# A causal attention with eight head pairs: the stacks of pairs 4 to 7 are filled as a range of their own, once the first pair's maxima rows are placed

## The chip, the cores and the metric

The kernel runs on the 8 cores of one Trainium2 chip. Every core runs the same program on its own input; no core waits for another. A run's time is the device time of the slowest core in microseconds, and the median of the runs is what is compared. One of the executions was recorded by the hardware profiler. All rows below are from core 7, the slowest of that execution, unless another core is named.

## The reference, cut to what matters

The model is a sequence of 2048 tokens with 128 channels through four residual blocks. The change lies in the third, a causal softmax attention with 16 heads of 8 channels:

```python
qkv = layernorm(x) @ W_qkv + b_qkv            # 2048 x 384
q, k, v = split(qkv)                          # each 16 heads x 2048 x 8
scores = einsum('bhqd,bhkd->bhqk', q, k) * 8 ** -0.5
scores = where(key <= query, scores, -inf)
out = softmax(scores) @ v                     # per head
x = x + out @ W_o + b_o
```

Ahead of it come a recurrent block and a mixture of experts, behind it six layers of windowed attention with feed-forward blocks. Each core gives 256 of the 2048 output tokens. It therefore needs the attention's outputs for the last 512 tokens of its own input only, against all 2048 keys.

## The kernel before, in words

**Stacks.** The scores are made by bf16 matmuls that are as exact as float32 ones. Each float32 value of q and k is split in three bf16 parts (`q_parts`, `k_parts`), and six products of parts (`PRODUCTS`) are summed over the contraction: 6 x 8 = 48 rows, a row for padding, and three rows for the negated maximum of each query. So each head has a stack of 52 rows in `k_all` (2048 columns) and `q_all` (512 columns); the two heads of a pair lie at partitions 0 and 64, the eight pairs beside each other in the free dimension. The 48 rows are filled by DMAs from `k_parts` and `q_parts`, inside the chip's memory (`fill`, line 587). One DMA writes 8 partitions, for one product, one half, and one range of pairs.

**Ranges of pairs.** `PAIR_RANGES` has two: pairs 0 and 1, and pairs 2 to 7. The first range is filled in the projection block (`causal_projections`): 12 DMAs of keys by SP, 6 of queries by POOL and 6 by ACT. The second is filled in the attention block (`causal_attention`, lines 758 to 768) by SP alone: 12 DMAs of keys, then 12 of queries, as soon as the first range is in place. The columns of the projection's weights are laid out on the host in the order that `PAIR_RANGES` gives, so that each fill reads neighbouring partitions.

**Maxima.** For each pair PE scores 512 queries against the keys in 32 pieces (line 794) into PSUM, and DVE takes the maximum of each piece (line 927). When all 32 are done, DVE reduces them, splits the result in three bf16 parts (lines 933 to 944), PE turns it (line 805), DVE copies it to `max_rows` (line 952), and two small DMAs put it into the three maxima rows of `q_all` (`place_maxima`, line 755). Pair 0's are issued by ACT and counted by `first_max_placed`; the other pairs' by POOL, counted by `max_placed`.

**Weights and values.** For each pair 16 steps follow, one for each 128 keys, numbered g = 0 to 127 over all pairs. A step is a filler matmul (`keep_busy`, line 810), two matmuls that give score less maximum (line 823), an Exp on ACT (line 915) and, each second step, four matmuls with the values (line 845). Before step 16n the PE waits for pair n's maxima rows (line 818).

**Order.** Every engine's order is written out by hand. PE and DVE make 44 pieces of maxima (all of pair 0, 12 of pair 1) ahead of step 0, then two pieces with each step. So piece 64, the first of pair 2, comes in step 10, and piece 128, the first of pair 4, in step 42.

Of the kernel before, what the change touches and what calls it, by code (L numbers as in the profile page):

```python
# [28 lines left out]
HEADS, DH = 16, 64  # L29
# [37 lines left out]
PRODUCTS = ((0, 0), (1, 0), (2, 0), (0, 1), (1, 1), (0, 2))  # L67
# [2 lines left out]

PAD_ROW, MAX_ROW, ROWS = KPROD, KPROD + 1, KPROD + 4

FIRST_PAIRS = 2
BUSY = 256
PAIR_RANGES = ((0, FIRST_PAIRS), (FIRST_PAIRS, HEADS // 2))
V_COLS = 32

CONSTS = (("ident", P), ("ones_mean", P), ("centre", P), ("ones_head", P), ("pair_sum", 2), ("causal", 2 * P), ("iota8", 8),
# [504 lines left out]
def fill(engine, to, parts, i, part, half, which, semaphore):  # L583

    p0, p1 = PAIR_RANGES[which]
    at, rows = 64 * half + i * D_C, slice(64 * half + p0 * D_C, 64 * half + p1 * D_C)
    engine.dma_start(to[at:at + D_C, p0:p1, :], parts[rows, part, :]).then_inc(semaphore, 16)


def fill_keys(engine, r, sem, i, half, which):  # L590

    fill(engine, r.k_all, r.k_parts, i, PRODUCTS[i][1], half, which, sem.keys_stacked[which])


def fill_queries(engine, r, sem, i, half, which):
    fill(engine, r.q_all, r.q_parts, i, PRODUCTS[i][0], half, which, sem.queries_stacked[which])


FILLS = 16 * 2 * len(PRODUCTS)
# [92 lines left out]
def causal_attention(nc, r, sem):  # L692
# [7 lines left out]
    NM, NSTEP = len(MAXES), TILES  # L700
# [48 lines left out]
    with nc.Block() as block:  # L749
# [8 lines left out]
        @block.sync  # L758
        def _(sp):
            sp.wait_ge(sem.keys_stacked[0], FILLS)  # L760
            sp.wait_ge(sem.queries_stacked[0], FILLS // 2)
            sp.wait_ge(sem.upper_queries_stacked, FILLS // 2)
            for i in range(len(PRODUCTS)):
                for half in range(2):
                    fill_keys(sp, r, sem, i, half, 1)
            for i in range(len(PRODUCTS)):
                for half in range(2):
                    fill_queries(sp, r, sem, i, half, 1)

        @block.gpsimd  # L770
        def _(pool):
# [9 lines left out]
        def _(pe):  # L781
            slot = 0

            def maxima(k):
                m, (half, qt, kb) = k // NM, MAXES[k % NM]
                keys = max_keys(qt, kb)
                bank = slot_bank(slot)
                rows = slice(64 * half, 64 * half + MAX_ROW)

                wait(pe, sem.slot_taken, taken_for(slot + 1 - half))  # L790
                if 4 <= slot < 7:
                    pe.wait_ge(sem.v_taken, slot - 3)
                diag = kb == BLOCKS - 1
                mm = pe.matmul(bank[:, 0:keys], r.q_all[rows, m, qt * P:(qt + 1) * P], r.k_all[rows, m, kb * BT:kb * BT + keys],  # L794
                               start=True, stop=not diag, skip_group_check=True)
                if diag:
                    mm = pe.matmul(bank[:, keys - P:keys], r.ident_bf[:, :], r.causal_bf[:, 0, :], start=False, stop=True, skip_group_check=True)
                mm.then_inc(sem.slot_filled, 1)

            def turn_maxima(m):  # L800

                pe.wait_ge(sem.max_split, 4 * m + 4)

                pe.wait_ge(sem.slot_taken, taken_for(slot))
                pe.matmul(turned_max(slot_bank(slot)), r.max_parts[:, :], r.ident_bf[:, :], start=True, stop=True, skip_group_check=True
                          ).then_inc(sem.slot_filled, 1)
# [53 lines left out]
            k = 0  # L860

            def more_maxima(upto):

                nonlocal k, slot
                while k < upto:
                    if k == NM * FIRST_PAIRS:
                        for s in (sem.keys_stacked[1], sem.queries_stacked[1]):
                            pe.wait_ge(s, FILLS)
                    maxima(k)
                    k += 1  # L870
                    slot += 1
                    if k % NM == TURN and k > NM:
                        turn_maxima(k // NM - 1)
                        slot += 1

            pe.wait_ge(sem.keys_stacked[0], FILLS)
            for s in (sem.queries_stacked[0], sem.upper_queries_stacked):
                pe.wait_ge(s, FILLS // 2)
            more_maxima(NM + LEAD)
            for g in range(LAST + 4):  # L880
                if g < LAST:
                    weights(g)
                more_maxima(maxima_by(g))
                if g == LAST_TURN:
                    turn_maxima(PAIRS - 1)
                    slot += 1
                if g >= 3 and g % 2 == 1:
                    values((g - 3) // 2) if (g - 3) // 2 < PAIRS * NTILE else None
                if g >= NSTEP + 4 and g % NSTEP == 4:
                    turn_outputs(g // NSTEP - 1)  # L890
                    slot += 1
# [686 lines left out]
def semaphores(nc, ctx):  # L1578
    sem = Record()
# [136 lines left out]
    sem.x_loaded = [ctx.enter_context(nc.semaphore(f"x_loaded{i}")) for i in range(2)]  # L1716
    sem.k_part_ready = [ctx.enter_context(nc.semaphore(f"k_part_ready{i}")) for i in range(3)]
    sem.swapped = [ctx.enter_context(nc.semaphore(f"swapped{i}")) for i in range(2)]
    sem.keys_stacked = [ctx.enter_context(nc.semaphore(f"keys_stacked{m}")) for m in range(2)]
    sem.queries_stacked = [ctx.enter_context(nc.semaphore(f"queries_stacked{m}")) for m in range(2)]  # L1720
    sem.wD_loaded = [ctx.enter_context(nc.semaphore(f"wD_loaded{i}")) for i in range(2)]
    sem.v_copied = [ctx.enter_context(nc.semaphore(f"v_copied{e}")) for e in ("_act", "_dve")]
    return sem
# [47 lines left out]
def program(nc, ins, out):  # L1771
    ctx = ExitStack()
    with ctx:
        r = Record()
        sem = semaphores(nc, ctx)

        def sb(name, shape, dt=fp32, within=None):
# [278 lines left out]
def laid_out(inputs):  # L2056

    import numpy as np
    d = {}
    rows = [(2 * p + half) * D_C + e for half in range(2) for p0, p1 in PAIR_RANGES for e in range(D_C) for p in range(p0, p1)]  # L2060
    w, b = inputs['L1_attn_W_qkv'], inputs['L1_attn_b_qkv']
# [46 lines left out]
```

## Time and profile before

| | us |
|---|---|
| median of 3 runs | 975.03 |
| lowest, highest | 974.35, 977.66 |
| the profiled execution's own time | 980.28 |
| its span on core 7, the slowest | 977.4 |
| spans of the other cores | 958.2 to 974.2 |

| core 7, busy in the span | us | share |
|---|---|---|
| PE | 790.5 | 81% |
| DVE | 630.8 | 65% |
| ACT | 533.8 | 55% |
| POOL | 207.3 | 21% |

The causal attention runs from about 204 us to 440 us of the span. A span runs from a core's first to its last instruction. In the rows below, idle time stands in brackets ahead of an instruction, with the instruction or transfer that ended it; PEclk is the granted share of TensorE's full clock of 2.4 GHz; PEld is the load of a matmul's stationary operand; an engine's name with a q (SPq, ACTq) is its sequencer.

### The profile page before, as it was taken

The page shows a single profiled execution, that of the slowest core. Times are in us where ns is not written, and L with a number is a line of the kernel's source. Part 1 is how long each engine was busy: PE and PEld are TensorE (multiplying, and loading weights), DVE is VectorE, ACT ScalarE, POOL GpSimd, SP SyncE. Part 2 cuts the span into 40 slices and gives each one's busy share as a digit, 9 for nine tenths or more (in the row PEclk, how much of TensorE's full clock was granted, in tenths as well). Part 3 has the DMA queues.
Part 4 walks back from the last instruction along what each step waited for, and adds up shares of the span by engine and source line. Part 5 has one row for each costly group of instructions (what it writes and reads, how often), then busy time and mean ns, then how long its engine had stood idle before and what let it go on. Part 6 is the DMA issues. An engine that isn't in the chain of part 4 may idle for free. (4 is left out here: it accounts for less than half of the span.)

```text
span 977.4 us, 18332 instructions; the slowest of 8 cores (958.2 to 977.4 us)
## 1 busy us (share of the span) xinstructions
PE 790.5 (81%) x6391; PEld 436.0 (45%) x6391; DVE 630.8 (65%) x1630; ACT 533.8 (55%) x1514; POOL 207.3 (21%) x255
## 2 busy tenths in 40 slices
PE   2667787662999999996898889898888989889977
PEld 1356322320232333333455545554554665566566
DVE  4997799764777777713775566466747646745662
ACT  2311566400555555573785577566746756845772
POOL 0100100100120000000562055205504522620340
PEclk9778899665899999997999989999999899987895
DMA  4100050045100000000520152025206204301210
GB/s 116 35 1 1 10 155 0 16 64 62 23 1 1 2 2 1 2 1 16 169 63 21 61 137 49 11 72 121 51 2 166 66 2 128 79 15 26 50 27 6
DMA packets 31365, 44.63 MB, mean 46 GB/s; under 512 B 6995, under 2 KB 27062, under 8 KB 30374
## 3 DMA queue, kind: packets, MB, share of 16 engines
q1 hardware_dynamic: 29100, 42.72, 18.3%
q8 instruction: 51, 0.84, 0.3%
q10 hardware_dynamic: 1470, 0.57, 0.3%
q14 instruction: 40, 0.33, 0.1%
q0 software_dynamic: 704, 0.18, 0.1%
HBM read 20.48 MB, written 0.13 MB: 21 GB/s over the span
## 5 line engine op out<-in xcount | busy, mean ns | idle before, releaser
L927 DVE TENSOR_REDUCE part_max<-psum 128x1 f32<-128x512 f32 (+3 forms) x256 | 148.4, 633 | 58.2 <-PE psum L794 55.8
L915 ACT ACTIVATE weights<-psum 128x936 f32<-128x936 f32 (+3 forms) x128 | 109.4, 884 | 100.2 <-PE psum L823 76.7
L1298 ACT ACTIVATE probs<-psum,neg_max,q_scale 128x86 f32<-128x86 f32 (+5 forms) x320 | 130.1, 424 | 44.8 <-DVE neg_max L1380 44.8
L1351 DVE TENSOR_TENSOR products<-psum,tabs 128x464 f32<-128x464 f32 (+5 forms) x192 | 89.3, 525 | 47.8 <-ACT sq_k L1268 30.1
L1436 POOL TENSOR_TENSOR probs<-probs,inv_sums 128x344 f32<-128x344 f32 (+5 forms) x96 | 63.6, 663 | 106.6 <-DVE inv_sums L1389 64.8
L794 PE MATMUL psum<-k_all,q_all 49*128 49x512 bf16 (+3 forms) x256 | 62.3, 406 | 26.6 <-DVE part_max L927 20.5
L1139 PE MATMUL psum<-ys,w_qk 128*128 128x464 f32 (+5 forms) x192 | 76.3, 523 | 8.8 <-PEq L1467 6.5
L1216 PE MATMUL psum<-turned_sb,v_win 86*64 86x54 f32 (+5 forms) x1280 | 56.9, 232 | 29.8 <-DVE turned_sb L1397 29.5
L1151 PE MATMUL psum<-w_v,ys 128*86 128x512 f32 (+5 forms) x160 | 77.9, 611 | 0.0
L1397 DVE COPY turned_sb<-psum 86x512 f32<-86x512 f32 (+5 forms) x96 | 56.8, 592 | 30.2 <-PE psum L1201 30.0
L1201 PE MATMUL psum<-ident,probs 128*86 128x128 f32 (+5 forms) x320 | 57.1, 295 | 15.2 <-ACT v_win L1259 10.5
L1216 PEld LDWEIGHTS psum<-turned_sb,v_win 86*64 86x64 f32 (+5 forms) x1280 | 50.6, 144 | 41.6 <-DVE turned_sb L1397 40.2
L1428 POOL TENSOR_TENSOR k_sum<-products,swapped 128x464 f32<-128x464 f32 (+5 forms) x48 | 47.2, 983 | 97.6 <-DMA swapped<-products 73.3
L1298 ACT ACTIVATION_READ_ACCUMULATOR probs<-psum,neg_max,q_scale 128x1 f32 x320 | 66.0, 206 | 0.0
L845 PE MATMUL psum<-weights,v_flat 128*32 128x468 f32 (+3 forms) x512 | 61.2, 541 | 1.9 <-ACT acc_sb L902 1.9
L1201 PEld LDWEIGHTS psum<-ident,probs 128*86 128x86 f32 (+5 forms) x320 | 35.3, 141 | 40.7 <-issue 30.9
L755 POOL DMA_DIRECT2D q_all<-max_rows x14 | 7.7, 552 | 213.3 <-DVE max_rows L952 213.0
L1389 DVE RECIPROCAL inv_sums<-sums 128x3 f32<-128x3 f32 (+1 forms) x96 | 16.1, 171 | 49.9 <-ACT probs L1298 49.7
L810 PEld LDWEIGHTS psum<-mask_bf,ident_bf 128*128 128x128 bf16 x128 | 12.9, 101 | 78.9 <-issue 37.1
L1307 ACT COPY attn<-psum 128x432 f32<-128x432 f32 (+11 forms) x54 | 24.7, 457 | 42.1 <-PE psum L1216 42.1
L810 PE MATMUL psum<-mask_bf,ident_bf 128*128 128x256 bf16 x128 | 36.6, 286 | 13.3 <-DMA q_all<-max_rows 12.9
L823 PE MATMUL psum<-q_all,k_all 52*128 52x468 bf16 (+3 forms) x256 | 46.4, 359 | 0.0
(240 smaller groups left out, 1512.1 us busy)
## 6 DMA issues: line engine op xcount, KB each, us to landing
w_qk<-in_w_qk SPq DMA_DIRECT2D x6, 1024.0 KB
swapped<-products SPq DMA_DIRECT2D x32, 116.0 KB, 2.3
swapped<-products SPq DMA_DIRECT2D x32, 108.0 KB, 2.3
swapped<-products SPq DMA_DIRECT2D x32, 98.0 KB, 2.2
w_v<-in_w_v SPq DMA_DIRECT2D x6, 512.0 KB
wo<-in_w_out SPq DMA_DIRECT2D x6, 512.0 KB
swapped<-products SPq DMA_DIRECT2D x32, 90.5 KB, 2.2
swapped<-products SPq DMA_DIRECT2D x32, 81.5 KB, 2.2
```

The source lines that it names most:

```text
L794: mm = pe.matmul(bank[:, 0:keys], r.q_all[rows, m, qt * P:(qt + 1) * P], r.k_all[rows, m, kb * BT:kb * BT + keys], start=True, stop=not di ...
L845: mm = pe.matmul(acc[32 * strip:32 * strip + V_COLS, q0:BT], r.v_flat[:, v0:v0 + V_COLS], r.weights[:, kt % 4, half, q0:BT], start=kt0 == ...
L915: act.activation(r.weights[:, g % 4, :, q0:BT], r.pairs[g % 2][:, :, q0:BT], ACT.Exp).then_inc(sem.exp_done, 1)
L927: dve.tensor_reduce(r.part_max[:, half, qt, kb:kb + 1], slot_bank(slot)[:, 0:max_keys(qt, kb)], AX.X, ALU.max).then_inc(sem.slot_taken, 1)
L1139: pe.matmul(bank[:, 0:WIN - x0], r.w_qk[s][:, i, u * P:(u + 1) * P], r.ys[:, x0:WIN], start=True, stop=True).then_inc(sem.projected, 1)
L1151: pe.matmul(v_bank(j)[0:kc, :], r.ys[:, first:first + kc], r.w_v[s][:, half * BT:(half + 1) * BT], start=True, stop=True).then_inc(sem.v_m ...
L1201: mm = pe.transpose(t_ps[0:kc, g * P:(g + 1) * P], r.probs[:, n % 3, part, g * kc:(g + 1) * kc], r.ident[:, :])
L1216: mm = pe.matmul(o_ps[64 * part:64 * part + 64, c * qc:(c + 1) * qc], r.v_win[0:kc, c, head * DH:(head + 1) * DH], r.turned_sb[0:kc, part, ...
L1298: e = act.activation(r.probs[:, n % 3, part, g * kc:(g + 1) * kc], s_ps[part][:, g * kc:(g + 1) * kc], ACT.Exp, bias=r.neg_max[:, n % 2, i ...
L1351: dve.tensor_tensor(r.products[:, n % 2, j, x0:WIN], bank[:, 0:WIN - x0], r.tabs[:, s, j, x0:WIN], ALU.mult).then_inc(sem.multiplied, 1)
L1397: dve.tensor_copy(r.turned_sb[0:kc, part, 0:cols], t_ps[0:kc, 0:cols]).then_inc(sem.turned_copied, 1)
L1436: pool.tensor_tensor(probs, probs, r.inv_sums[:, n % 2, of_head(part)].unsqueeze(2).to_broadcast([P, lay.pairs, kc]), ALU.mult).then_inc(s ...
```

## The change

`PAIR_RANGES` gets three entries: pairs 0 and 1, pairs 2 and 3, pairs 4 to 7. In the attention block SP issues the 24 fills of pairs 2 and 3 at the point where it issued the old second range. Then it waits for `first_max_placed` to reach 32 (both DMAs of pair 0's maxima rows landed), and issues the 24 fills of pairs 4 to 7. PE waits for the second range before piece 64, as before, and for the third before piece 128. The bytes filled are the same; the 24 transfers of pairs 2 to 7 become 48 smaller ones.

```diff
-FIRST_PAIRS = 2
+FIRST_PAIRS, NEXT_PAIRS = 2, 4
 BUSY = 256
-PAIR_RANGES = ((0, FIRST_PAIRS), (FIRST_PAIRS, HEADS // 2))
+PAIR_RANGES = ((0, FIRST_PAIRS), (FIRST_PAIRS, NEXT_PAIRS), (NEXT_PAIRS, HEADS // 2))
@@ causal_attention, SP
-            for i in range(len(PRODUCTS)):
-                for half in range(2):
-                    fill_keys(sp, r, sem, i, half, 1)
-            for i in range(len(PRODUCTS)):
-                for half in range(2):
-                    fill_queries(sp, r, sem, i, half, 1)
+            for which in (1, 2):
+                if which == 2:
+                    sp.wait_ge(sem.first_max_placed, 32)
+                for i in range(len(PRODUCTS)):
+                    for half in range(2):
+                        fill_keys(sp, r, sem, i, half, which)
+                for i in range(len(PRODUCTS)):
+                    for half in range(2):
+                        fill_queries(sp, r, sem, i, half, which)
@@ causal_attention, PE, more_maxima
-                    if k == NM * FIRST_PAIRS:
-                        for s in (sem.keys_stacked[1], sem.queries_stacked[1]):
-                            pe.wait_ge(s, FILLS)
+                    for which in (1, 2):
+                        if k == NM * PAIR_RANGES[which][0]:
+                            pe.wait_ge(sem.keys_stacked[which], FILLS)
+                            pe.wait_ge(sem.queries_stacked[which], FILLS)
@@ the semaphores keys_stacked and queries_stacked: range(2) becomes range(3)
```

SP's order in the attention block, before; `8x6x2048` is 8 partitions, 6 pairs, 2048 keys:

```order
L758 UNCONDITIONAL_BRANCH [waits barrier_Pool_Activation_PE_DVE_SP_release]
L587 DMA k_all<-k_parts 8x6x2048 [waits upper_queries_stacked,queries_stacked0,keys_stacked0]
L587 DMA k_all<-k_parts 8x6x2048 x11
L587 DMA q_all<-q_parts 8x6x512 x12
L749 UNCONDITIONAL_BRANCH
```

and of the changed kernel:

```order
L758 UNCONDITIONAL_BRANCH [waits barrier_Pool_Activation_PE_DVE_SP_release]
L587 DMA k_all<-k_parts 8x2x2048 [waits upper_queries_stacked,queries_stacked0,keys_stacked0]
L587 DMA k_all<-k_parts 8x2x2048 x11
L587 DMA q_all<-q_parts 8x2x512 x12
L587 DMA k_all<-k_parts 8x4x2048 [waits first_max_placed]
L587 DMA k_all<-k_parts 8x4x2048 x11
L587 DMA q_all<-q_parts 8x4x512 x12
L749 UNCONDITIONAL_BRANCH
```

One run of 24 fills has become two, with the wait for pair 0's maxima rows between them.

PE's order around step 42 of the changed kernel, whose lines lie three further down than before (`L797` is the piece of maxima, 794 before; `L813` the filler that opens a step, 810 before; `L826` the scores, `L848` the values):

```order
L848 MATMUL psum<-weights,v_flat 32x468 [waits exp_done]
L848 MATMUL psum<-weights,v_flat 32x468 x3
L813 MATMUL psum<-mask_bf,ident_bf 128x256 [waits exp_done]
L826 MATMUL psum<-q_all,k_all 128x468 x2
L797 MATMUL psum<-k_all,q_all 128x512 [waits slot_taken,queries_stacked2,keys_stacked2]
L797 MATMUL psum<-k_all,q_all 128x512 [waits slot_taken]
L813 MATMUL psum<-mask_bf,ident_bf 128x256 [waits exp_done]
```

The matmuls of PE and their sequence are those of before; the first piece of pair 4 now has the third range's semaphores among its waits, where before it had `slot_taken` alone.

## Rows read from the trace of the kernel before

**Rows 1.** the page, the span in 40 slices of 24.4 us.

```profile
PE   2667787662999999996898889898888989889977
...
DMA  4100050045100000000520152025206204301210
```

**Rows 2.** waits, core 7, 200 to 260 us: total, times, longest.

```profile
DVE part_max L927 <- PE psum L794: 21.9, 8, 13.0
ACT weights L915 <- PE psum L823: 21.5, 7, 15.1
...
PE psum L810 <- DMA q_all<-max_rows: 12.9, 1, 12.9
```

**Rows 3.** timeline: start us, length us, engine, line; around the idle stretch.

```profile
230.21 0.61 PE L794 MATMUL psum<-k_all,q_all 49*128 49x512 bf16 x2 [0.79 <-DVE part_max L927]
243.76 0.39 PE L810 MATMUL psum<-mask_bf,ident_bf 128*128 128x256 bf16 x1 [12.94 <-DMA q_all<-max_rows]
...
226.70 1.57 ACTq L755 DMA_DIRECT2D q_all<-max_rows  x2
...
229.46 2.68 DVE L927 TENSOR_REDUCE part_max<-psum 128x1 f32<-128x512 f32 x4 [0.26 <-PE psum L794]
245.12 1.29 DVE L927 TENSOR_REDUCE part_max<-psum 128x1 f32<-128x512 f32 x2 [12.98 <-PE psum L794]
```

**Rows 4.** timeline of SP: its DMA issues in the attention block.

```profile
204.57 9.58 SPq L587 DMA_DIRECT2D k_all<-k_parts  x12
214.19 21.96 SPq L587 DMA_DIRECT2D q_all<-q_parts  x12
```

**Rows 5.** line L587, 190 to 199 us: landings of five query fills that POOL issued.

```profile
DMA to landing us min/median/max: 2.6/3.0/4.7
```

**Rows 6.** DMA queues, 204.5 to 245.2 us: packets, MB, share.

```profile
q1 hardware_dynamic: 853, 2.52, 49.7%
```

**Rows 7.** DMA queues, 245.2 to 250.4 us, in 40 slices.

```profile
GB/s 71 118 126 118 95 110 126 110 103 134 102 110 110 134 87 110 134 110 95 150 95 110 110 126 95 110 134 95 63 40 24 24 8 0 0 0 0 0 0 0
```

**Rows 8.** DMA queues, 228.3 to 237 us: every queue that moved a packet.

```profile
q1 hardware_dynamic: 155, 0.55, 51.8%
q14 instruction: 1, 0.01, 0.7%
```

**Rows 9.** DMA queues, 237 to 244 us.

```profile
q10 hardware_dynamic: 30, 0.01, 1.2%
```

**Rows 10.** line L755, 260 to 270 us: the second pair's rows.

```profile
L755 POOL DMA_DIRECT2D q_all<-max_rows x2: 555/566/578, 265.3 to 265.9; - x2
...
DMA to landing us min/median/max: 1.7/1.7/1.7
```

**Rows 11.** timeline of PE: the steps' first matmuls, L810.

```profile
246.82 0.42 PE L810 MATMUL psum<-mask_bf,ident_bf 128*128 128x256 bf16 x1
...
251.21 0.39 PE L810 MATMUL psum<-mask_bf,ident_bf 128*128 128x256 bf16 x1
...
255.07 0.28 PE L810 MATMUL psum<-mask_bf,ident_bf 128*128 128x256 bf16 x1
...
257.91 0.28 PE L810 MATMUL psum<-mask_bf,ident_bf 128*128 128x256 bf16 x1
...
271.17 0.28 PE L810 MATMUL psum<-mask_bf,ident_bf 128*128 128x256 bf16 x1
```

**Rows 12.** windows of core 7: busy by engine, PEclk, DMA share, GB/s.

```profile
231.00:243.70 12.70, 0.00 (x0) 0.00 (x0) 1.14 (x2) 0.00 (x0) 0.00 (x0) 0.50 0.52 64
243.70:252.40 8.70, 8.64 (x35) 1.78 (x35) 4.71 (x8) 4.05 (x5) 0.00 (x0) 0.50 0.35 66
```

**Rows 13.** the same of core 0, from its restart.

```profile
252.20:268.70 16.50, 16.50 (x68) 3.34 (x68) 9.57 (x16) 7.60 (x8) 0.00 (x0) 0.50 0.17 37
```

**Rows 14.** waits of core 0, 200 to 262 us.

```profile
PE psum L810 <- DMA q_all<-max_rows: 12.5, 1, 12.5
```

**Rows 15.** waits, 262 to 977 us, those that a DMA ended.

```profile
POOL k_sum L1428 <- DMA swapped<-products: 73.3, 11, 9.6
```

More of the change, by code:

```diff
@@ L1718, in semaphores @@
     sem.swapped = [ctx.enter_context(nc.semaphore(f"swapped{i}")) for i in range(2)]
-    sem.keys_stacked = [ctx.enter_context(nc.semaphore(f"keys_stacked{m}")) for m in range(2)]
-    sem.queries_stacked = [ctx.enter_context(nc.semaphore(f"queries_stacked{m}")) for m in range(2)]
+    sem.keys_stacked = [ctx.enter_context(nc.semaphore(f"keys_stacked{m}")) for m in range(3)]
+    sem.queries_stacked = [ctx.enter_context(nc.semaphore(f"queries_stacked{m}")) for m in range(3)]
     sem.wD_loaded = [ctx.enter_context(nc.semaphore(f"wD_loaded{i}")) for i in range(2)]
```

## The prediction

> **What bounds the kernel now.** I start at the page's slices [rows 1]. The causal attention is slices 8 to 17. In the tenth slice (220 to 244 us) PE stands at 2 tenths between 6 and 6, while the DMA share is 5: engines idle and transfers running at once. The waits of that stretch [rows 2] name the reason. PE sat 12.9 us in one piece ahead of line 810 until the transfer `q_all<-max_rows` was there, DVE 13.0 us and ACT 15.1 us in one piece for PE. The timeline [rows 3] gives the place. PE's last piece of maxima starts at 230.21 and ends at 230.82; the filler that opens step 0 starts at 243.76, after 12.94 us of idle. Yet ACT had issued the two small transfers at 226.70, over by 228.27. So they took until about 243.7 to land, 15.4 us after their issue, where the same two transfers of pair 1, at a time with nothing else on the DMA engines, land in 1.7 us [rows 10].
>
> What runs meanwhile is SP's second range. SP issues 12 fills of keys and 12 of queries from 204.57 on [rows 4]: 12 x 192 KB and 12 x 48 KB, 2.88 MB in units of 1024. Its queue, q1, moves 2.52 MB in 40.7 us, 62 GB/s, with half of the DMA engines' time in use [rows 6], and goes on to about 249.6, the slice in which the flow ends [rows 7]. From 228.3 to 237, nearly 9 us, ACT's queue q10 moved no packet at all; q1 moved 155 [rows 8]. Then q10's 30 packets went between 237 and 244 [rows 9]. Pair 0's rows stood behind fills that nobody needs before step 10. Outside this stretch no DMA holds up PE, DVE or ACT: the waits to the end of the span that a DMA ended are POOL's in the windowed layers, with the largest 73.3 us over 11 times [rows 15].
>
> **The change part by part.**
>
> *Range 1 (pairs 2 and 3), from 204.57 as before.* 12 x 64 KB and 12 x 16 KB are 0.98 MB; at 62 GB/s, 15.8 us. SP's issue rate may set the time instead: 12 key fills went out in 9.58 us [rows 4], so 24 take about 19. It is over by about 224, and landed by 226, before ACT's issue at 226.70. PE asks for it in step 10, some 17 us after step 0, so that wait costs nothing.
>
> *Pair 0's rows.* With the engines empty they land about 1.7 us after the second issue, near 229.5. The nearest bad case is 4.7 us, the slowest of POOL's query fills issued beside the first range [rows 5], which is 232 and costs 1.4 us. I take no wait: PE gets to step 0 at 230.82. This removes the whole 12.94 us. What is late next there is nothing: DVE ends its last piece at 232.14 (229.46 + 2.68) and before took up the next at 245.12, 12.98 later [rows 3], so its own chain moves by the same amount.
>
> *Range 2 (pairs 4 to 7).* SP's wait ends near 229.6 and nothing is queued behind it on SP but the fills. 12 x 128 KB of keys, 1.57 MB, take 25.4 us at 62 GB/s; 12 x 32 KB of queries, 0.39 MB, take 3.7 us at the 100 to 110 GB/s of [rows 7]. With 1 us to start, keys run until about 256 and queries until about 260. PE wants them in step 42. From step 6 to step 8 takes 2.84 us [rows 11], so step 42 is about 60 us behind step 0, at 291 or later. SP has 48 issues in the block instead of 24, and nothing else to do in it.
>
> *Pair 1's rows, a collision that was not there before.* POOL issues them at 265.3 and 265.9 and they land 1.7 us later [rows 10]; step 16, which waits for them, starts at 271.17 [rows 11]. Moved forward by 12.94 these are 252.4, 252.9 and 258.2. Then range 2 is still under way. From below: they pass as if alone, land at 254.6 and cost nothing. From above: they go behind all of range 2, land at about 260.6, and step 16 is late by 2.4 us. In between: q10's packets did not stand behind the whole backlog, but behind about 9 us of q1's, 155 packets [rows 8]. At 253.5 about 2.5 us of keys are left, some 40 packets of 4 KB, and then queries in packets of 1 KB. Behind 155 packets that is 257.5 or so, and no stall; behind the same number of bytes (0.55 MB) it is the end of range 2. I take 1.0 us.
>
> On this the Trainium skill has a rule that speaks for the lower end. DMA: Bandwidth & Descriptors, section "Queues, rings and completion order", says that each DMA engine goes round the queues that have work and changes after a packet. By it pair 1's rows would pass in a turn or two, the stall would be 0, and the sum 12.9. The trace does not agree for pair 0's rows: 155 packets of q1 and none of q10 in 8.7 us [rows 8]. The same page, under "Why a DMA increments its semaphore by 16 and not by 1", has the number of engines of a transfer from the slowest dimensions of its two sides; 8 partitions make 8 of 16, and the share of 49.7% [rows 6] agrees. All fills of the changed kernel keep 8 partitions as their outer dimension.
>
> *The clock.* PE's granted clock is 0.50 (1.2 GHz) in the idle stretch and for 8.7 us after the restart [rows 12]; on core 0 for 16.5 us [rows 13]. At this level two steps with values take 4.39 us (246.82 to 251.21), at full clock 2.84 [rows 11]: 0.35 us lost for each us. Without the idle stretch the rise could come earlier, at best at once (8.7 x 0.35 = 3.0 us gained), or as late as core 0's (7.8 x 0.35 = 2.7 us lost). Most of a gain would be taken back, since range 2's end does not move with PE: step 16 would ask earlier for rows that come no earlier. I count 0.
>
> *The sum.* 12.9 - 1.0 = 11.9 us. On core 0 the idle stretch was 12.5 us [rows 14], so that other cores gain nearly the same, and the slowest stays about what it was. Against the profiled execution's own 980.28 that is 968.4. This execution lies 5.25 above the median of the three runs, and I move the median by the same amount: 975.03 - 11.9 = 963.1 us.
>
> **The rivals.**
>
> *A. No collision.* Pair 1's rows pass between the fills, or the clock rises sooner, and the gain is 12.9 to 14: 961 to 962.1. For it: POOL's own small fills beside the first range landed in 3.0 us in the median [rows 5]. Against: these had only a short backlog ahead of them, and pair 0's rows waited 15.4 us.
>
> *B. Behind all fills.* The rows wait for range 2's end, or range 2 runs slower than 62 GB/s, and core 0's late clock is the slowest core's. Stall 2.4 us, and up to 2.7 more: gain 10.5 down to 7.8, 964.5 to 967.2. For it: pair 0's rows landed only 6 us before the last query fill.
>
> *C. Nothing is gained.* The stretch would only move: if pair 0's rows are late for a reason other than q1's fills, PE waits at step 0 as before, 975. Against it are the 1.7 us of [rows 10] and that q10 moved only as the key fills thinned out.
>
> *D. Slower.* One mechanism: pair 1's rows are held by range 2 so long that step 16 starts later than the 271.17 of before. It decides from a landing later than that, so range 2 would have to run on until about 271, 41 us for 1.97 MB, 48 GB/s instead of 62. Were it held at 35 GB/s (56 us, 286), the kernel would be 15 us slower at this place, 990. The steady 62 GB/s of 40 us [rows 6], while PE and DVE were at work, speaks against it.
>
> **How the numbers follow.** My forecast, a gain of 11 to 12.9 us (962.1 to 964), has 0.50; A 0.20; B 0.22; C 0.04; D 0.02; 0.02 is left for a small gain between B and C. A measurement of this kernel can tell 0.3%, 2.9 us, from no change; before's own runs span 3.3 us. A, B and the forecast are all faster by more than that: 0.94 with a share of the remainder; within 0.3% 0.04; slower 0.02. The range takes in A to 961 and B to 967, and the spread of a median of runs, about 1 us: 960.0 to 967.5.
>
> **What would show it.** In the changed kernel's profile: ACT's two transfers issued near 226.7 and the first filler of line 813 near 230.9 without a DMA wait ahead of it (if an idle stretch stays, range 1 was not over or C holds). SP's third block of issues begins near 229.6. Pair 1's rows are issued by POOL near 252.4; the step that waits for them should begin between 258.2 and 260.6, with at most 2.4 us of idle ahead of it, released by `q_all<-max_rows`. That line tells the forecast from A and B. No wait of PE for `k_all<-k_parts` in steps 10 or 42. The end of the attention, and so the span, moves forward by the same 12 us. The prediction is wrong if range 2's transfers last beyond 262, if the half clock lasts much longer than 9 us after step 0, or if later stages give back what this one gained.

## The result: 0.6% faster, half of what was forecast

| | median, us | lowest, highest | runs |
|---|---|---|---|
| before | 980.36 | 973.45, 1013.57 | 22 |
| changed | 974.54 | 968.22, 983.45 | 22 |

The ratio of the changed kernel to the one before is 0.9942, with a 95% interval of 0.9921 to 0.9963: 5.7 us less, and not the 11.9 forecast. The table and its medians have all 22 executions of each; this ratio and those below leave out the executions in which the cores of one die ran longer at a lower granted clock. The kernel before, too, had a median 5.3 us higher in its 22 runs than in the three shown ahead of the prediction. So 974.5 stands against the forecast 963.1 by 11.4 us, of which 5.3 are the starting point and 6.1 the missing gain.

The profiled execution of the changed kernel took 976.76 us; core 0 is the slowest of it, with a span of 974.2. Its page, the PE and the DMA slices (24.4 us each), beside [rows 1]:

```profile
PE   2667798566799999996988889888889889878987
...
DMA  4100040032500000000531072105205204210210
```

The tenth slice, which stood at 2 for PE (between 6 and 9, not between 6 and 6 as the prediction has it), is now at 6. But the eleventh, which stood at 9 for PE and 1 for DMA, has 7 and 5: something new waits there. The waits of core 0 from 225 to 320 us (us in total, times, longest), beside [rows 2]:

```profile
ACT weights L919 <- PE psum L826: 37.9, 24, 6.1
...
DVE part_max L931 <- PE psum L797: 24.9, 20, 5.0
...
PE psum L813 <- DMA q_all<-max_rows: 4.1, 1, 4.1
```

One wait of PE for `q_all<-max_rows` is left, 4.1 us, and its place is another. The timeline of PE and of SP's and POOL's issues, beside [rows 3, 4, 10] (start, length, in brackets the idle time ahead and its releaser):

```profile
235.70 0.61 PE L797 MATMUL psum<-k_all,q_all 49*128 49x512 bf16 x2 [0.78 <-DVE part_max L931]
236.24 0.40 PE L813 MATMUL psum<-mask_bf,ident_bf 128*128 128x256 bf16 x1
...
267.59 0.37 PE L813 MATMUL psum<-mask_bf,ident_bf 128*128 128x256 bf16 x1 [4.08 <-DMA q_all<-max_rows]
```

```profile
218.99 8.46 SPq L587 DMA_DIRECT2D q_all<-q_parts  x12
234.86 8.46 SPq L587 DMA_DIRECT2D k_all<-k_parts  x12
243.36 8.46 SPq L587 DMA_DIRECT2D q_all<-q_parts  x12
```

```profile
257.55 1.13 POOL L755 DMA_DIRECT2D q_all<-max_rows  x2 [57.12 <-DVE max_rows L956]
```

Step 0's filler (line 813, 810 before) starts at 236.24, right behind the last piece of maxima at 235.70. The first piece of maxima starts at 210.1, so that step 0 comes 26.2 us behind it, as on every core; before it was 39.2 on core 7, and 38.7 to 39.2 on the eight cores. The idle time ahead of step 0 (12.94 us in [rows 3], 12.5 to 12.9 on the eight cores) is gone on every core. SP's third block of issues starts at 234.86, as soon as pair 0's rows are there. POOL issues pair 1's rows at 257.55 and 258.12. Step 16 should have started at 263.5, but starts at 267.59, 4.08 us late. The landings and the queues of this stretch:

```profile
L755 POOL DMA_DIRECT2D q_all<-max_rows x2: 555/566/578, 257.5 to 258.1; - x2
...
DMA to landing us min/median/max: 2.3/5.8/9.3
```

```profile
GB/s 0 80 110 50 95 45 60 60 70 50 75 45 80 40 70 55 70 75 50 40 80 50 70 70 50 75 45 55 65 70 70 51 55 71 92 89 83 85 3 0
...
q1 hardware_dynamic: 960, 1.97, 49.0%
...
q0 software_dynamic: 64, 0.01, 0.3%
```

q0, on which POOL's transfers run, in the queues from 262.8 to 267.5 us:

```profile
q0 software_dynamic: 32, 0.01, 1.7%
```

The second of the two transfers took 9.3 us where it took 1.7 before [rows 10], and landed at 267.46. The last query fill of pairs 4 to 7 landed at 267.25: q1's flow ends in the last slice but two. The 2.3 us that the view gives the first transfer are not the landing of its bytes. Both transfers count on one semaphore, 32 increments in all, and 2.3 us is when the 16th came. Of their 64 packets on q0, 32 went at once, between 258.8 and 259.4, and none of these was larger than 16 bytes. The other 32, with all six packets of 1 KB, which are the 6 KB of both transfers, went from 265.7 to 266.0, beside q1's last packets. So both rows came out only with the end of range 2; it was so on all eight cores.

Then a second loss follows. The windows of core 0 (busy by engine, PEclk, DMA share, GB/s), beside [rows 12]: the idle stretch, what follows, and a later pair for comparison.

```profile
263.50:264.70 1.20, 0.02 (x2) 0.00 (x0) 0.45 (x1) 0.00 (x0) 1.20 (x1) 1.00 0.59 85
264.70:288.60 23.90, 21.01 (x90) 5.59 (x90) 10.16 (x19) 8.39 (x10) 0.29 (x1) 0.50 0.03 4
288.60:301.00 12.40, 11.27 (x80) 3.52 (x79) 9.74 (x22) 5.99 (x8) 1.14 (x2) 1.00 0.01 2
301.00:327.10 26.10, 23.93 (x172) 7.95 (x170) 19.98 (x41) 14.06 (x17) 1.08 (x2) 1.00 0.01 1
```

1.2 us after PE fell idle its granted clock went to 0.50 and stayed there for 23.9 us. A pair's 16 steps take 26.05 us at full clock (the last row, and each pair of before but the first). Steps 16 to 32 took 33.4 here. On the eight cores:

| core | idle ahead of step 16, us | half clock after it, us | steps 16 to 32, us | attention, us |
|---|---|---|---|---|
| 0 | 4.08 | 23.9 | 33.4 | 234.1 |
| 1 | 2.69 | 10.2 | 28.8 | 228.3 |
| 2 | 2.00 | 10.2 | 29.1 | 234.3 |
| 3 | 2.86 | 10.2 | 28.7 | 228.4 |
| 4 | 4.24 | 17.1 | 31.9 | 232.6 |
| 5 | 3.01 | 10.2 | 28.6 | 228.1 |
| 6 | 4.23 | 17.1 | 31.8 | 232.5 |
| 7 | 2.71 | 10.2 | 28.8 | 228.4 |

(Attention: from the first piece of maxima to the last step's filler. On core 2 the clock rose late after step 0, so that its step 16 was due later and waited less, and it had one more stretch at half clock, of 10.2 us, near the end.) Before, the attention took 235.2 to 235.8 us on seven cores and 237.9 on core 0. In the mean it is now 230.8 instead of 235.9: 5.0 us, near the 5.7 that the times show.

### The profile page after: what moved, and what is told of

The parts are those of the page before. It is cut to its first block and busy times, and to the rows that moved or that the text cites. A ratio compares the mean times of both kernels' runs of the same rounds, so it can differ in the third digit from the quotient of the medians.

```text
span 974.2 us, 18357 instructions; the slowest of 8 cores (958.7 to 974.2 us)
## 1 busy us (share of the span) xinstructions
PE 798.9 (82%) x6391; PEld 433.8 (45%) x6391; DVE 630.5 (65%) x1630; ACT 533.9 (55%) x1514; POOL 207.1 (21%) x255
## 5 line engine op out<-in xcount | busy, mean ns | idle before, releaser
L797 PE MATMUL psum<-k_all,q_all 49*128 49x512 bf16 (+3 forms) x256 | 64.4, 420 | 26.4 <-DVE part_max L931 19.6
L1401 DVE COPY turned_sb<-psum 86x512 f32<-86x512 f32 (+5 forms) x96 | 56.7, 591 | 29.0 <-PE psum L1205 28.7
L848 PE MATMUL psum<-weights,v_flat 128*32 128x468 f32 (+3 forms) x512 | 64.0, 563 | 1.7 <-ACT acc_sb L906 1.7
L755 POOL DMA_DIRECT2D q_all<-max_rows x14 | 7.7, 552 | 212.2 <-DVE max_rows L956 211.9
L826 PE MATMUL psum<-q_all,k_all 52*128 52x468 bf16 (+3 forms) x256 | 48.0, 372 | 0.0
L514 PE MATMUL psum<-wexp,hT 128*128 128x512 f32 x64 | 41.6, 735 | 5.5 <-ACT scaled_exp L578 5.5
L813 PEld LDWEIGHTS psum<-mask_bf,ident_bf 128*128 128x128 bf16 x128 | 13.1, 103 | 73.5 <-issue 47.4
```

Of the source, the lines that this page charges most:

```text
L848: mm = pe.matmul(acc[32 * strip:32 * strip + V_COLS, q0:BT], r.v_flat[:, v0:v0 + V_COLS], r.weights[:, kt % 4, half, q0:BT], start=kt0 == ...
L1401: dve.tensor_copy(r.turned_sb[0:kc, part, 0:cols], t_ps[0:kc, 0:cols]).then_inc(sem.turned_copied, 1)
```

## The experiments

**Four ranges.** Pairs 4 to 7 are filled in two halves, the second after pair 1's rows are placed.

```diff
-PAIR_RANGES = ((0, FIRST_PAIRS), (FIRST_PAIRS, NEXT_PAIRS), (NEXT_PAIRS, HEADS // 2))
+PAIR_RANGES = ((0, 2), (2, 4), (4, 6), (6, HEADS // 2))
-            for which in (1, 2):
+            for which in (1, 2, 3):
                 if which == 2:
                     sp.wait_ge(sem.first_max_placed, 32)
+                if which == 3:
+                    sp.wait_ge(sem.max_placed, 32)
```

> Range 2 (pairs 4 to 7) is cut again: pairs 4 and 5 are filled after pair 0's maxima rows are placed, pairs 6 and 7 after pair 1's. Theory (collision): in the changed kernel pair 1's rows, issued 21.4 us after step 0, stand behind all of range 2, which runs until 31 us after step 0; PE idles 2.7 to 4.1 us ahead of step 16, and that idle lets the granted clock fall for 10 to 24 us. Here range 2 is half as large and over by about 16 us after step 0, so step 16 has no wait for a DMA, step 0 to step 16 takes 27.5 us (31.4 and 30.2 in the changed kernel), steps 16 to 32 take 26.05 us at full clock, and the attention from its first piece of maxima to its last step takes 222.5 to 223.5 us on every core (235.8 before, 228.1 to 234.3 changed). The time is 12 us below before, ratio 0.987. Rival (clock): the clock falls about 28 us after step 0 whatever happens at step 16, since the long rest ahead of step 0 is gone; then steps 16 to 32 still take 28.6 to 33.4 us, and the ratio is 0.991. Rival (POOL): pair 1's rows are late for a reason of POOL's own; then the wait ahead of step 16 stays at 2.7 to 4.1 us.

Measured: ratio 0.9913 (0.9876 to 0.9951), median 971.27 in 7 runs. On seven cores the attention took 222.2 to 222.8 us, on one (late rise of the clock after step 0) 225.8. Pair 1's rows on core 4, and the windows of its steps 0 to 16 and 16 to 32:

```profile
L755 POOL DMA_DIRECT2D q_all<-max_rows x2: 555/566/578, 256.3 to 256.9; - x2
...
DMA to landing us min/median/max: 1.7/1.7/1.7
```

```profile
235.00:262.20 27.20, 25.48 (x155) 7.05 (x154) 20.60 (x41) 13.71 (x16) 5.78 (x6) 0.85 0.27 45
262.20:288.20 26.00, 23.83 (x171) 7.92 (x169) 19.87 (x41) 14.05 (x17) 2.68 (x4) 1.00 0.20 30
```

The rows land in 1.7 us again, no core waits at step 16, and the clock, once it has risen after step 0 (hence the 0.85 of the first window), stays at 1.00, although transfers run in both windows (27% and 20%). Steps 16 to 32 take 26.05 us on all eight cores. This refutes the clock rival and the POOL rival: with the queue empty, both losses are gone. It is the traces that decide it and not the time: the ratio expected was 0.987, the clock rival's 0.991, and 0.991 came. The attention gave 13.0 us, the time 8.5.

**No wait.** Three ranges, but SP's wait is taken out.

```diff
-                if which == 2:
-                    sp.wait_ge(sem.first_max_placed, 32)
```

> Three ranges as in the changed kernel, but SP does not wait for pair 0's maxima rows between the second and the third. If the wait is what brought the gain at step 0, PE idles there again for 10 to 13 us and the time is that of before within 3 us; step 16 has no wait, since all fills are over before it. If the cut into smaller transfers by itself let pair 0's rows through, the idle time is under 3 us.

Measured: 976.42 us in one run, within 3 us of before as expected; attention 232.4 to 232.9 us on seven cores, 236.0 on one. PE of core 1 at step 0:

```profile
240.78 0.39 PE L811 MATMUL psum<-mask_bf,ident_bf 128*128 128x256 bf16 x1 [10.00 <-DMA q_all<-max_rows]
```

The idle time is 9.8 to 10.3 us on the eight cores, and step 16 has no wait; SP's wait brings the first to nothing and brings in the second. The cut into smaller transfers by itself took 2.2 to 3.1 us off the way to step 0 (36.1 to 36.6 us instead of 38.7 to 39.2), a part that neither expectation had.

**Fillers ahead of the wait.** PE runs matmuls that nothing reads ahead of its wait for pair 1's rows.

```diff
+                if g == NSTEP:
+                    for _ in range(FILLERS):      # 18
+                        keep_busy(banks[2 * (g % 2)])
                 if kt == 0:
                     pe.wait_ge(*((sem.max_placed, 32 * n) if n > 0 else (sem.first_max_placed, 32)))
```

> The changed kernel with 18 more filler matmuls on PE ahead of its wait for pair 1's maxima rows (step 16), about 4 us of work at full clock that nothing reads. Transfers are the same. Theory (idle makes the clock fall): step 0 to step 16 takes 30 to 32 us as in the changed kernel, but PE is not idle in it, the clock stays at 1.0, steps 16 to 32 take 26.05 us instead of 28.6 to 33.4, and the time is 3 to 5 us below the changed kernel's (ratio to before 0.990). Rival (the clock falls for another reason, such as the long dense work after step 0): it falls near 28 us after step 0 all the same, steps 16 to 32 stay at 28.6 to 33.4 us and the ratio at 0.994.

Measured: ratio 0.9915 (0.9887 to 0.9943), median 970.89 in 12 runs. I had the size of the fillers wrong: one behind the other they take 0.109 us each, 2.0 us in all, so that an idle time was left, of two sizes. Core 0 and then core 1: the wait at step 16 (total, times, longest), and the windows of the idle time and of the 16 steps behind it.

```profile
PE psum L814 <- DMA q_all<-max_rows: 2.1, 1, 2.1
```

```profile
267.30:269.40 2.10, 0.02 (x1) 0.00 (x1) 0.00 (x0) 0.00 (x0) 0.00 (x0) 0.99 0.19 26
269.40:300.50 31.10, 29.80 (x165) 8.95 (x169) 19.01 (x38) 14.27 (x17) 1.14 (x2) 0.73 0.00 1
```

```profile
PE psum L814 <- DMA q_all<-max_rows: 1.0, 1, 1.0
```

```profile
258.00:259.00 1.00, 0.04 (x2) 0.01 (x1) 0.00 (x0) 0.00 (x0) 0.00 (x0) 1.00 0.00 0
259.00:285.10 26.10, 23.94 (x170) 7.97 (x170) 19.48 (x40) 14.06 (x17) 1.14 (x2) 1.00 0.00 1
```

On cores 1, 3, 5 and 7 the idle time was 0.6 to 1.0 us, and the clock stayed up. On cores 0, 2 and 4 it was 1.9 to 2.1 us, and the clock fell for 17.1 to 20.5 us. On core 6 it was 2.1 us and the clock did not fall. All cores had the same transfers in the same order; they ended some 1 us later on the even cores, as in the changed kernel.

**Forty fillers.** The same with 40 of them, 4.4 us.

```diff
-FILLERS = 18
+FILLERS = 40
```

> The changed kernel with 40 fillers of 0.107 us ahead of the wait at step 16 instead of the 18 tried before (which took 1.9 us and left 0.6 to 0.96 us of idle on four cores, whose clock stayed up, and 1.9 to 2.1 us on four, of which three fell). Now 4.3 us: no idle is left on any core. Theory (idle makes the clock fall): no core's clock falls, steps 16 to 32 take 26.05 us on all 8, attention 226 to 227 us on all, which is the stall alone. Ratio to before 0.990. Rival (another reason): the even cores fall again and stand at 232.

Measured: ratio 0.9954 (0.9918 to 0.999), median 973.39 in 12 runs. No idle time was left on any core and no clock fell behind step 0's rise; the attention took 226.7 to 227.0 us on seven cores, and 230.1 on core 0, where the clock rose 17.1 us after step 0. Core 4, steps 0 to 16 and the 16 behind the fillers:

```profile
230.90:257.90 27.00, 25.28 (x155) 7.03 (x153) 20.51 (x40) 13.71 (x16) 5.71 (x5) 0.86 0.54 64
262.20:288.30 26.10, 23.92 (x172) 7.95 (x170) 19.34 (x40) 14.05 (x17) 1.14 (x2) 1.00 0.00 1
```

The traces bear out the theory. The times do not show it: 0.990 was expected, outside the interval, and this ratio is no better than the changed kernel's own. Why 40 fillers came out slower than 18, with the shorter attention, stays open.

**Idle without fills.** Four ranges, but POOL scales its tables before it issues pair 1's rows, which makes them late.

```diff
             for m in range(1, PAIRS):
-                place_maxima(pool, m, sem.max_placed)
                 if m == 1:
                     pool.wait_ge(sem.base_loaded, 16)
+                    pool.wait_ge(sem.slot_taken, turned_slot[m] + 1)
                     scale_tables(pool, r, sem, 0)
+                place_maxima(pool, m, sem.max_placed)
```

> Four ranges (no transfer in flight ahead of step 16), but POOL scales its four tables (6.19 us) before it issues pair 1's maxima rows instead of after. The rows are issued about 27.8 us after step 0, land near 29.5, and PE idles 2 to 2.8 us ahead of step 16 with no fill anywhere near. Theory (a short idle of PE makes the clock fall, whatever caused it): the clock falls within 4 us of the idle on most cores, for 10 to 24 us, steps 16 to 32 take 28.6 to 33.4 us, attention 227 to 233 us. Rival (the fall needs the running transfers): steps 16 to 32 take 26.05 us and the attention 225.0 us, 2.5 above the four ranges alone.

Measured: ratio 0.9923 (0.988 to 0.9966), median 972.82 in 10 runs; attention 227.1 to 228.3 us. Core 0: PE at step 16, the queues from 247 to 258 us, and the windows of the idle time and of what follows.

```profile
258.76 0.27 PE L816 MATMUL psum<-mask_bf,ident_bf 128*128 128x256 bf16 x1 [2.47 <-DMA q_all<-max_rows]
```

```profile
q8 instruction: 1, 0.02, 0.7%
q0 software_dynamic: 32, 0.00, 0.3%
```

```profile
256.30:258.80 2.50, 0.04 (x1) 0.07 (x1) 0.41 (x1) 0.00 (x0) 1.23 (x3) 1.00 0.02 3
258.80:287.00 28.20, 26.48 (x169) 8.02 (x170) 19.63 (x40) 14.05 (x17) 1.08 (x2) 0.88 0.22 36
260.50:267.30 6.80, 6.80 (x33) 1.50 (x34) 3.79 (x7) 2.91 (x4) 0.00 (x0) 0.50 0.50 81
```

Every core idled 2.5 us, and on every core the clock fell, for 6.8 or 10.2 us (10 to 24 had been expected); steps 16 to 32 took 28.2 to 28.9 us. No fill ran ahead of the idle time or in it. The fills of pairs 6 and 7 ran right behind it; in the changed kernel nothing ran there. So what the falls have in common is PE's rest.

**Query fills later.** SP issues the query fills of pairs 4 to 7 only after pair 1's rows are placed; the key fills as in the changed kernel.

```diff
+                if which == 2:
+                    sp.wait_ge(sem.max_placed, 32)
                 for i in range(len(PRODUCTS)):
                     for half in range(2):
                         fill_queries(sp, r, sem, i, half, which)
```

> The changed kernel, but in both later ranges SP... the 12 query fills of pairs 4 to 7 are issued only after pair 1's maxima rows are placed; its 12 key fills as in the changed kernel. Theory (pair 1's rows pass only when everything that was in SP's queue is through): the key fills end 26.5 us after step 0, the rows land just behind them at about 26.7, and step 16, due 27.4 after step 0, waits for 0 to 0.5 us; the clock stays up, attention 222.5 to 224 us, ratio 0.987 to 0.988. Rival (the rows wait for a fixed time or number of packets, 7 to 9 us, whatever is in the queue): they land near 30 us after step 0, step 16 waits 2 to 3 us, and the clock falls as in the changed kernel.

> The changed kernel with the query fills of pairs 4 to 7 issued after pair 1's maxima rows are placed, once more. No wait at step 16, attention 222.3 to 222.8 us, ratio to before 0.986 to 0.990, and below the changed kernel in the same rounds by 4 to 8 us.

Measured: ratios 0.988 (0.9849 to 0.991) and 0.9906 (0.9875 to 0.9936), medians 966.67 and 968.35, in 7 and 12 runs. The attention took 222.3 to 222.9 us on all 16 cores of the two profiles. Core 0 of the first: pair 1's rows, and steps 0 to 16 and 16 to 32.

```profile
L755 POOL DMA_DIRECT2D q_all<-max_rows x2: 557/569/581, 259.8 to 260.4; - x2
...
DMA to landing us min/median/max: 2.3/3.7/5.1
```

```profile
238.80:265.70 26.90, 25.18 (x155) 7.03 (x153) 20.58 (x41) 13.72 (x16) 5.76 (x5) 0.87 0.49 59
265.70:291.80 26.10, 23.93 (x172) 7.95 (x170) 19.97 (x41) 14.05 (x17) 2.71 (x4) 1.00 0.05 16
```

The rows now took 5.1 us from the second issue and landed 26.7 us after step 0, 0.4 behind the last key fill (26.3); in the changed kernel it was 9.3 us, and 0.2 behind the last query fill. So POOL's rows wait for what is left in SP's queue, and not for a fixed time. For ACT's in the kernel before this does not hold as it stands: they landed at 243.7 on core 7, though all 12 key fills and eight query fills had been issued by 227.0, as ACT issued them, and the last key fill landed only at 245.1. What makes the difference is not shown. Step 16, due 27 us after step 0, has no idle time on any core. This is the fastest kernel here. (The second ratio lies a little above the 0.986 to 0.990 expected.)

**The changed kernel again**, on the same chip.

> The changed kernel once more, on the chip of its neighbours here. Step 16 waits 2.0 to 4.3 us on every core, the clock falls behind it, attention 228 to 234 us; ratio to before 0.993 to 0.995.

Measured: ratio 0.9963 (0.9924 to 1.0001), median 973.8 in 12 runs. 0.993 to 0.995 had been expected; the interval reaches 1, so that these 12 runs alone do not tell the changed kernel from before. Step 16 waited 4.0 to 4.3 us on the even cores and 2.7 to 3.1 on the odd; the clock fell on all eight, for 17.1 to 20.5 and for 10.2 us; attention 228.2 to 233.7 us. Run beside it, the query fills later were 5.5 us faster (4 to 8 expected).

**Before again, three times**, for the part behind the attention.

> The kernel before, once more, for the time of what follows the attention. In the profiled execution of before the rest of the span took 524.1 us in the mean of the cores (514.9 to 537.0); in the nine profiled executions of the other kernels 521.7 to 530.6, mean 526.2. If the rest does not depend on the attention's length, this one lies between 521 and 531. If a shorter attention makes the rest longer (a lower clock later, say), it lies at 524 or below.

> The same again: 521 to 531 us for the rest in the mean of the cores if it does not depend on the attention's length; at 524 or below if it does. Attention 235 to 238 us, with 12.4 to 12.9 us of idle ahead of step 0.

> The same a third time. The mean over the four executions of before is the number to be put beside 526.2: within 2 us of it, the rest gives nothing back that these runs can tell; 523 or less, it gives back a part of the gain.

Measured: the rest of the span took 524.4, 527.0 and 521.1 us in the mean of the cores; with the first 524.1 the mean of the four is 524.2, 2.0 below 526.2. The bound that I had set for "gives nothing back" was 2, that for "gives back" was 523. It lies between the two. Single cores differ by up to 22 us in this part within one execution, and within each execution the longer ones have more time at half clock there, so this stays open. (In two of the three executions cores 4 and 5 stood at a low granted clock for some 156 us of the attention, which took them 246.3 to 253.9 us; elsewhere it took 235.0 to 236.6 us.)

Beside the slowest core, the mean of the eight cores' spans, over the executions of which the ratios are made, stands here against what the attention gave in the one profile of each:

| kernel | mean of the cores, us | below before | attention below before, by the profiles |
|---|---|---|---|
| before | 967.6 | | |
| changed, twice | 961.7, 961.1 | 5.9, 6.5 | 5.0, 5.4 |
| fillers, 18 | 957.9 | 9.7 | 7.5 |
| fillers, 40 | 961.1 | 6.5 | 8.6 |
| idle without fills | 961.3 | 6.3 | 8.2 |
| four ranges | 957.8 | 9.8 | 13.0 |
| query fills later, twice | 956.2, 957.3 | 11.4, 10.3 | 13.3, 13.3 |

The order is roughly that of the stages, but single kernels are off by 1 to 3 us, to both sides. Where nothing is lost at step 16 (the last two rows), 10 to 11 us of the 13 show. What became of the rest is the question that the runs of before left open.

## Why the prediction was wrong

- **The 12.94 us ahead of step 0** went as worked out. Step 0 follows the first piece of maxima by 26.2 us instead of 38.7 to 39.2 on every core. Range 1 was over 7.1 to 7.5 us ahead of step 0, pair 0's rows landed in time, and DVE's idle time of 12.98 us is gone too (the longest there is 1.3 on core 0). No wait for a range at steps 10 and 42 was found either. Rival C is refuted by this.
- **Pair 1's rows: the term that was mis-sized.** I took 1.0 us from a range of 0 to 2.4. Measured were 2.0 to 4.3 us, 3.4 in the mean of 16 cores and above my upper end on 15 of them. Two things are in it. I let the rows pass after a certain amount of q1's backlog, by [rows 8]; they passed only with its end, as *query fills later* showed by moving that end. And I had range 2 too short. It began at 234.86, 1.4 us ahead of step 0, and ended 30.8 to 31.0 us behind step 0 on the even cores and 29.7 to 29.8 on the odd, where I had 29 (260 less 230.8): on core 0 the keys ran until 26.5 instead of 25, and the 0.39 MB of queries for 4.5 us instead of 3.7. Rival B had the mechanism, with a stall that was too small.
- **The clock: the step that failed.** I counted it at 0 and looked only at its rise after step 0, which came after 7.5 to 8.7 us on seven cores, much as before. That a new idle time of a few us could let it fall again I had not looked for, though the cost of half clock was there, from [rows 11]. Without a word in the sum it took 2.5 to 7.4 us of steps 16 to 32 on each core, 4.2 in the mean of the two profiles: more, in that mean, than the stall that caused it. *Fillers* and *idle without fills* tie it to PE's rest; the four ranges and the query fills later show it gone with the rest.
- **The sum again.** 12.8 less 3.4 of idle time less 4.2 at half clock is 5.2 us, the mean over both profiles of the changed kernel; the times gave 5.7.
- **Rival A** falls: POOL's rows landed 9.3 us after the second issue, behind all the fills, not in 1.7. The prediction held [rows 8] against the Trainium skill's rule that a DMA engine goes round its queues packet by packet. That reading is not shown. The page it cites, DMA: Bandwidth & Descriptors, "Queues, rings and completion order", gives such a packet as about 9 to 17 descriptors, with 64 as the ceiling. A packet of the profile's count is much smaller: it is one piece of 4 KB, of 1 KB, or an increment. The 155 of [rows 8], over the 8 engines that the fills use, are 19 for each engine. In the changed kernel 478 to 510 packets of q1, by core, went between POOL's second issue and the rows' bytes, 60 to 64 for each engine. Both are more than the page's typical packet and within its ceiling, so that these traces neither confirm the rule nor refute it. They do refute the stall of 0 that the prediction drew from it.
- **The starting point.** The median of three runs was 5.3 us below that of 22. The forecast of a time inherited that, and the range of 7.5 us left no room for it.
- **Slower (D)** did not come. The hold that it starts from is what happened, at a much lower price: step 16 comes 57.5 us after the first piece of maxima on core 0 (267.6 less 210.1), where it came 66.6 us after it on core 7 before (271.2 less 204.6).
- **A slip** that changes nothing: 12 fills of 192 KB and 12 of 48 KB are 2,880 KB, 2.95 MB as the rows count them, and not 2.88. With it the rows fit: 2.52 MB until 245.2 us [rows 6] and the rest by 249.6.

## What to carry to other kernels

A bulk transfer that is moved behind an urgent one will meet the next urgent one: when a kernel has a periodic small transfer, cut the bulk so that each piece is over before the next one is issued (here a bulk of 1.97 MB took 32 us between small transfers that come every 26 us, and issuing its last 0.39 MB later was enough). Price a new wait of the matmul engine not by its own length alone: look in the trace for what the clock did after the other waits, and add it. A median of three runs is not a base for an absolute forecast finer than the spread of the slowest core.

## What the runs showed of the hardware

- A rest of PE of 1.9 to 4.3 us after dense work was followed by half clock in 27 of 28 cases (the changed kernel's two profiles, three of the four longer rests with 18 fillers, the eight with POOL's delay), for 6.8 to 23.9 us; rests of 0.6 to 1.0 us, four cases, were followed by none.
- Two small transfers of 3 KB on POOL's queue landed 9.3 us after the second issue beside key and query fills on SP's, 0.2 us behind the last of them, and 5.1 us after it, 0.4 behind the last, where only key fills were there (core 0). Alone it took 1.7. Half of their packets, none over 16 bytes, went at once, and all that held their bytes went late. The landing that the view gives the first of two transfers on one semaphore can be 7 us too early for that reason (2.3 instead of some 9).
- The fills of 128 KB landed about 2.1 us apart once their flow was under way, on every core. Counted from step 0, the odd cores were through with range 2 some 1.0 to 1.4 us earlier than the even ones, and at step 16 0.7 to 1.3 us earlier, in both profiles of the changed kernel.
